# A recurrence layer's round reordered: exponentials ahead of the relus, one norm's moments a round later, x1 right behind the feed-forward sum

### Which function is being tuned?

```python
def _L1_attn_ref(x, ...):
    xn = layer_norm(x, ln1_g, ln1_b)
    xx = token_shift(xn)
    xk = xn * att_mix_k + xx * (1.0 - att_mix_k)
    ...
    k = jnp.einsum('btc,dc->btd', xk, Wk)
    v = jnp.einsum('btc,dc->btd', xv, Wv)
    sr = jax.nn.sigmoid(jnp.einsum('btc,dc->btd', xr, Wr))
    rwkv = sr * wkv(time_decay, time_first, k, v)   # scan over the tokens
    x = x + jnp.einsum('btd,cd->btc', rwkv, Wo)      # x1
    xn2 = layer_norm(x, ln2_g, ln2_b)
    ...
    kf = jnp.square(jax.nn.relu(jnp.einsum('btc,fc->btf', xk2, Wk_ffn)))
    kv = jnp.einsum('btf,cf->btc', kf, Wv_ffn)
    return x + jax.nn.sigmoid(jnp.einsum('btc,dc->btd', xr2, Wr_ffn)) * kv   # out3
...
x = x + _layernorm(_L1_attn_ref(_layernorm(x, axis=-1), ...), axis=-1)
```

### Which lines change?

On ScalarE, exponentials 2 and 3 of the next sequence stand behind the gate's tanh and ahead of all relus, and the last norm of sequence b - 1 is applied behind the squares, not at the start of the round. On VectorE, the moments of the last norm of sequence b - 1 are taken in round b, ahead of the scans; the moments of x of sequence b + 3 come behind the feed-forward sum, and x1 of the next sequence and its moments end the round. out3 has two buffers for this. On GpSimd the product and sum of the denominators come first, then the power, then those of the numerators.

```diff
--- before.py
+++ after.py
@@ -1677,7 +1677,7 @@
         square = sb("square", [P, FCH, TOK])
         tanh_g = sb("tanh_g", [P, TOK])
         kv_gated = sb("kv_gated", [P, TOK])
-        out3 = sb("out3", [P, TILES, C])
+        out3 = [sb(f"out3_{i}", [P, TILES, C]) for i in range(2)]
         yn = sb("yn", [P, TILES, C])
 
         filled = sem("filled")
@@ -1716,52 +1716,54 @@
 
             @block.gpsimd
             def _(pool):
-                def past(b):
-                    pool.wait_ge(exps_done, 4 * b + 3)
-                    pool.wait_ge(scans, 3 * b + 1)
-                    pool.tensor_tensor(past_1[:, :], exps[:, 2, :], denom[:, 0:TOK], ALU.mult)\
+                def past(b, n):
+                    entered, passed, total = ((denom, past_1, sum_1), (numer, past_v, sum_v))[n]
+                    pool.wait_ge(exps_done, 4 * b + 4)
+                    pool.wait_ge(scans, 3 * b + 1 + 2 * n)
+                    pool.tensor_tensor(passed[:, :], exps[:, 2, :], entered[:, 0:TOK], ALU.mult)\
                         .then_inc(past_done, 1)
-                    pool.wait_ge(exps_done, 4 * b + 4)
-                    pool.wait_ge(past_done, 2 * b + 1)
-                    pool.tensor_tensor(sum_1[:, :], past_1[:, :], exps[:, 3, :], ALU.add).then_inc(sums_done, 1)
-                    pool.wait_ge(scans, 3 * b + 3)
-                    pool.tensor_tensor(past_v[:, :], exps[:, 2, :], numer[:, 0:TOK], ALU.mult)\
-                        .then_inc(past_done, 1)
-                    pool.wait_ge(now_v_done, b + 1)
-                    pool.wait_ge(past_done, 2 * b + 2)
-                    pool.tensor_tensor(sum_v[:, :], past_v[:, :], now_v[:, :], ALU.add).then_inc(sums_done, 1)
+                    if n == 1:
+                        pool.wait_ge(now_v_done, b + 1)
+                    pool.wait_ge(past_done, 2 * b + n + 1)
+                    pool.tensor_tensor(total[:, :], passed[:, :], (exps[:, 3, :], now_v[:, :])[n], ALU.add)\
+                        .then_inc(sums_done, 1)
 
                 def add(b):
                     pool.wait_ge(yn_done, 4 * b + 4)
                     xs_ = x[:, bass.ds(4 * b, TILES), :]
                     pool.tensor_tensor(xs_, xs_, yn[:, :, :], ALU.add).then_inc(x_added, 1)
 
-                def body(b, start=False, after=3):
-                    norm_1.take_power(pool, b)
+                def body(b):
+                    after = SEQS - 1 - b
+                    if b >= 1:
+                        norm_3.take_power(pool, b - 1)
+                    if after >= 1:
+                        past(b + 1, 0)
+                    if after >= 2:
+                        first.second_power(pool, b + 2)
+                    if after >= 1:
+                        past(b + 1, 1)
+                    if b >= 2:
+                        add(b - 2)
+                    if after >= 3:
+                        norm_x.take_power(pool, b + 3)
+                    if after >= 1:
+                        norm_1.take_power(pool, b + 1)
+                    if after == 1:
+                        r.norm.take_power(pool, 0)
                     if after == 0:
                         r.split_x(pool, 0, 0)
                         r.norm.take_power(pool, 1)
-                    if after >= 2:
-                        first.second_power(pool, b + 2)
-                    if after >= 1:
-                        past(b + 1)
-                    if not start:
-                        add(b - 1)
-                    if after >= 3:
-                        norm_x.take_power(pool, b + 3)
-                    norm_3.take_power(pool, b)
 
                 first.second_power(pool, 1)
-                past(0)
+                past(0, 0)
+                past(0, 1)
                 norm_x.take_power(pool, 2)
-                body(0, start=True)
-                for b in range(1, SEQS - 3):
+                norm_1.take_power(pool, 0)
+                for b in range(SEQS):
                     body(b)
-                body(SEQS - 3, after=2)
-                body(SEQS - 2, after=1)
-
-                r.norm.take_power(pool, 0)
-                body(SEQS - 1, after=0)
+                add(SEQS - 2)
+                norm_3.take_power(pool, SEQS - 1)
                 add(SEQS - 1)
 
             @block.scalar
@@ -1780,30 +1782,27 @@
                     act.activation(xn2T[:, 1:1 + TOK], x1_bank[:, :], ACT.Identity, scale=w["g2"][:, :],
                                    bias=w["b2"][:, :]).then_inc(xn2T_done, 1)
 
-                def squares(b, after):
+                def squares(b):
                     for f in range(FCH):
-                        if after >= 1 and f in (1, 2):
-                            exponent(b + 1, f + 1)
                         n = b * FCH + f
                         act.wait_ge(f_done, n + 1)
                         act.activation(relu[:, f, :], f_bank[f % 2][:, :], ACT.Relu).then_inc(relu_done, 1)
                         act.wait_ge(relu_done, n + 1)
                         act.activation(square[:, f, :], relu[:, f, :], ACT.Square).then_inc(square_done, 1)
-                        if after == 0 and f == 0:
+                        if b == SEQS - 1 and f == 0:
                             r.exponents(act, 0)
 
                 def gate_g(b):
                     act.wait_ge(gate_projected, b + 1)
                     act.activation(tanh_g[:, :], x1_bank[:, :], ACT.Tanh, scale=0.5).then_inc(tanh_g_done, 1)
 
-                def apply_3(b, first=False):
-                    if not first:
+                def apply_3(b):
+                    if b >= 1:
                         act.wait_ge(x_added, b)
-                    norm_3.apply(act, b, lambda t: yn[:, t, :], lambda t: out3[:, t, :])
-
-                def body(b, start=False, second=False, after=2):
-                    if not start:
-                        apply_3(b - 1, second)
+                    norm_3.apply(act, b, lambda t: yn[:, t, :], lambda t: out3[b % 2][:, t, :])
+
+                def body(b):
+                    after = SEQS - 1 - b
                     if after >= 2:
                         first.apply_x(act, b + 2)
                     if after == 0:
@@ -1815,10 +1814,16 @@
                     else:
                         r.move_xT(act, 0, 0)
                     gate_g(b)
-                    squares(b, after)
+                    if after >= 1:
+                        exponent(b + 1, 2)
+                        exponent(b + 1, 3)
+                    squares(b)
                     if after >= 2:
                         first.scale_xs(act, b + 2)
                         first.move_xT(act, b + 2)
+                    if b >= 1:
+                        apply_3(b - 1)
+                    if after >= 2:
                         gate_r(b + 2)
 
                 act.wait_ge(weights_loaded, weights_count)
@@ -1830,12 +1835,8 @@
                     exponent(0, n)
                 first.move_xT(act, 1)
                 gate_r(1)
-                body(0, start=True)
-                body(1, second=True)
-                for b in range(2, SEQS - 2):
+                for b in range(SEQS):
                     body(b)
-                body(SEQS - 2, after=1)
-                body(SEQS - 1, after=0)
                 act.wait_ge(front.filled, 3)
                 r.move_coef(act, 0, 0)
                 apply_3(SEQS - 1)
@@ -1971,6 +1972,9 @@
                                              op0=ALU.add, op1=ALU.mult).then_inc(gated_done, 1)
 
                 def add_x1(b):
+                    if b >= 1:
+
+                        dve.wait_ge(out3_done, 2 * b)
                     dve.wait_ge(x1_projected, b + 1)
                     dve.scalar_tensor_tensor(out=x1[:, :, :], in0=tiles(x1_bank[:, :]), scalar=0.5,
                                              in1=xs[:, bass.ds(4 * b, TILES), :], op0=ALU.mult, op1=ALU.add)\
@@ -1992,13 +1996,20 @@
                     dve.scalar_tensor_tensor(out=kv_gated[:, :], in0=tanh_g[:, :], scalar=1.0, in1=kv_bank[:, :],
                                              op0=ALU.add, op1=ALU.mult).then_inc(out3_done, 1)
                     dve.wait_ge(out3_done, 2 * b + 1)
-                    dve.scalar_tensor_tensor(out=out3[:, :, :], in0=tiles(kv_gated[:, :]), scalar=0.5,
+                    dve.scalar_tensor_tensor(out=out3[b % 2][:, :, :], in0=tiles(kv_gated[:, :]), scalar=0.5,
                                              in1=x1[:, :, :], op0=ALU.mult, op1=ALU.add).then_inc(out3_done, 1)
 
-                def body(b, after=3):
+                def moments_1(b):
                     add_x1(b)
                     dve.wait_ge(x1_done, b + 1)
                     norm_1.take_moments(dve, b, lambda t: x1[:, t, :])
+
+                def moments_3(b):
+                    dve.wait_ge(out3_done, 2 * b + 2)
+                    norm_3.take_moments(dve, b, lambda t: out3[b % 2][:, t, :])
+
+                def body(b):
+                    after = SEQS - 1 - b
```

(18 more changed lines are left out.)

### Where does the old version spend its time?

How to read it: one execution, slowest core, us unless ns; L and a number is a source line. 1 busy time by engine, 2 the same in 40 slices (tenths; PEclk the granted TensorE clock), 3 DMA queues, 4 the chain that set the end, 5 groups by cost and what they waited for, 6 DMA issues and landing times. The chain is left out here.

```text
span 941.1 us, 17584 instructions
## 1 busy us (share of the span) xinstructions
PE 743.6 (79%) x5888; PEld 534.5 (57%) x5888; DVE 695.7 (74%) x1933; ACT 490.1 (52%) x955; POOL 427.4 (45%) x455
## 2 busy tenths in 40 slices
PE   3497889897846587888657778886599999999993
PEld 1265666675635476676434445554466666666672
DVE  5565887778745988878478888888567787778862
ACT  4243655554533243434335554554487767777771
POOL 7433555555544622223234444443354555445552
PEclk8799999999976799879779998897799999999997
DMA  5414333222040000000000000000000000000003
GB/s 143 92 35 84 70 71 60 55 54 49 5 129 0 1 1 1 0 0 1 0 1 0 1 1 0 1 1 1 1 1 0 1 1 1 0 0 0 1 1 89
DMA packets 31640, 22.47 MB, mean 24 GB/s; under 512 B 6302, under 2 KB 30540, under 8 KB 31564
## 3 DMA queue, kind: packets, MB, share of 16 engines
q1 hardware_dynamic: 31564, 21.50, 10.5%
HBM read 6.41 MB, written 2.10 MB: 9 GB/s over the span
## 5 line engine op out<-in xcount | busy, mean ns | idle before, releaser
L1283 POOL TENSOR_TENSOR re_weighed_low<-re_weighed,re_weighed_high 128x512 fp32r<-128x512 f32 x64 | 86.6, 1354 | 109.3 <-ACT re_weighed_high L1343 107.5
L265 POOL TENSOR_SCALAR_AFFINE_SELECT at_probs<-at_probs 128x512 f32<-128x512 f32 x128 | 81.3, 638 | 103.9 <-ACT at_probs L360 102.8
L580 DVE TENSOR_REDUCE at_neg_max<-bank 128x4 f32<-128x512 f32 x128 | 86.0, 686 | 55.8 <-PE bank L451 54.8
L360 ACT ACTIVATE at_probs<-bank 128x512 f32<-128x512 f32 x128 | 75.8, 595 | 93.0 <-PE bank L477 92.8
L1476 DVE TENSOR_TENSOR re_weighed<-re_hidden,bank 128x512 f32<-128x512 f32 x120 | 81.5, 684 | 57.0 <-ACT re_hidden L1331 44.1
L1331 ACT ACTIVATE re_hidden<-bank,b 128x512 f32<-128x512 f32 x128 | 87.7, 685 | 32.6 <-PE bank L858 30.5
L1343 ACT ACTIVATE re_weighed_high<-re_weighed 128x512 fp32r<-128x512 f32 x120 | 75.3, 628 | 28.2 <-DVE re_weighed L1476 27.2
L1414 PE MATMUL bank<-re_weighed_high,re_high_w 128*128 128x512 f32 x128 | 72.6, 567 | 2.8 <-DVE re_weighed_low L1283 2.4
L856 PE MATMUL bank<-rer_x_high,high_w 128*128 128x512 f32 x128 | 55.5, 433 | 7.9 <-PEq L1715 7.9
L446 PE MATMUL bank<-at_mask,ident_bf 128*128 128x512 bf16 x128 | 51.2, 400 | 12.1 <-DVE at_neg_max L580 8.2
L477 PE MATMUL bank<-at_q_rows,at_k_rows 128*128 128x128 bf16 x512 | 49.6, 221 | 6.3 <-DMA at_q_rows<-at_max_partsT 5.4
(11 more groups left out here) (315 smaller groups left out, 2048.2 us busy)
## 6 DMA issues: line engine op xcount, KB each, us to landing
at_q_rows<-at_q SPq DMA_DIRECT2D x48, 128.0 KB
at_k_rows<-at_k SPq DMA_DIRECT2D x48, 128.0 KB
out<-x_tokens SPq DMA_DIRECT2D x1, 2048.0 KB, 8.7
w<-in_L_ffn_eW SPq DMA_DIRECT2D x2, 960.0 KB
at_q_rows<-at_max_partsT SPq DMA_DIRECT2D x48, 8.0 KB, 2.2
x_tokens<-in_L_attn_x SPq DMA_DIRECT2D x1, 256.0 KB, 2.8
gate<-in_L_ffn_experts_gate SPq DMA_DIRECT2D x1, 256.0 KB, 9.7
up<-in_L_ffn_experts_up SPq DMA_DIRECT2D x1, 256.0 KB, 11.2
```

The lines of the kernel that those rows point to most:

```text
L265: pool.affine_select(out=slot, in_=slot, compare_op=ALU.is_ge, fill=0.0, base=0, pattern=[[0, GROUP], [1, P]], channel_multiplier=-1)\
L360: act.activation(probs[:, n % PROBS, :], key_bank[u % 2][:, :], ACT.Exp, scale=SCALE)\
L580: dve.tensor_reduce(neg_max[:, t, g * GROUP:(g + 1) * GROUP], score_bank[u % 2][:, :].rearrange("p (j k) -> p j k", k=P), AX.X, ALU.max, n ...
L1283: engine.tensor_tensor(weighed_low[:, s, :], source[:, i % HIDDEN, :], weighed_high[:, s, :].bitcast(FP32), ALU.subtract).then_inc(done, 1)
```

### How long did it take before?

| | before |
|---|---|
| time, median of 3 runs (lowest to highest) | 943.62 us (937.04 to 946.2) |
| the profiled execution: its time, its span | 943.07 us, 941.1 us |
| mean granted TensorE clock, share of full speed | 0.908 |
| busy over the span: TensorE matmul, VectorE, ScalarE, GpSimd | 743.6, 695.7, 490.1, 427.4 us |
| first and last x1 of the layer (start) | 484.0, 657.0 us |
| last instruction of the layer (GpSimd adds yn to x) | 680.81 to 682.07 us |

### What did the forecast say?

VectorE was taken to set the pace, with GpSimd as the next limit. From 943.6 us, about 10 us over seven rounds and 1.5 us at the end were subtracted, giving about 932 us, range 925 to 939.

### What happened to the run time?

Faster: a run takes 0.68% less time than it did.

The kernel after takes 936.95 us (median of 20 runs, 930.52 to 940.02), against 944.02 us before (20 runs): 0.9932 of the time before, 95% interval 0.9913 to 0.9952. That is 7 us less, a real gain, but under 1%. (The 943.62 us in the table of before is the median of three of these 20 runs.)

The account below looks back on a forecast made before the run.

Parts of the forecast that it names:

- The cause of the gain: Recurrence rounds: VectorE's wait for the fourth exponential, taken only between the relus, goes away; 2.7 us a round.
- the likeliest class, faster by over 1%: Whole kernel: chance 0.6 of faster by over 1%, against 0.35 within 1% and 0.05 slower.
- The last norm's moments fill the time until the exponentials are there: VectorE: these moments, put ahead of the scans, occupy it until the exponentials arrive, two to three microseconds earlier than before.
- The waits for GpSimd, 1.6 us a round: VectorE's new waits: about 0.5 us before the reciprocal and about 1.1 after it, subtracted from the 2.7 us gain.
- The step behind it: VectorE after the reciprocal: waits about 1.1 us, as GpSimd needs 4.4 us while the reciprocal runs 3.34.
- VectorE's own work: VectorE's fixed list of operations in the rounds: claimed to stay the same under the change.
- Seven rounds, about 10 us: Recurrence layer: a gain of 1.4 us a round, over seven rounds about 10 us in all.
- the lower of the two values: Gain per round: 1.1 us, up to 2 with a shorter power or an old wait of 3.3 us.
- I count 1.5 us: Layer's end: x1 no longer behind two sets of moments, 3 us, some of it returning in the last round; 1.5 gained.

### Why was the prediction right and where it failed?

**The cause of the gain** is the one that the prediction named: VectorE waited for the fourth exponential, which ScalarE took between the relus, 16.0 us in six rounds and 18.4 in all seven, and now takes ahead of them. With this move alone, made in the kernel before, the ratio was 0.9922 (0.9885 to 0.9960), as much as the whole change's 0.9932; with everything but this move it was 1.0013 (0.9990 to 1.0036). Direction, pace-setter (VectorE, busy 23.45 of 25 us after) and range (925 to 939 us, measured 936.95) held. The time of 932 us was 5 us too low, and the likeliest class, faster by over 1%, did not come: 0.7%.

**"The last norm's moments fill the time until the exponentials are there"**: not needed. With the exponentials alone now_v waited for nothing. What the other moves do is trade one wait for others. With the exponentials alone VectorE waits up to 1.57 us a round for the transposed x1, because ScalarE still applies two norms ahead of it; the whole change applies one of them earlier, and then waits for GpSimd.

**The waits for GpSimd, 1.6 us a round**: a little too small, and of another make. The reciprocal waits 0.5 us in five rounds, as said, and 1.9 and 2.0 in the other two. The step behind it was to wait 1.1 us, with GpSimd's power at 1.85 us, as the row had it where it ran beside a scan of VectorE; the power took 1.02 us there and the wait is 0.34. In its place VectorE's own work got longer, which the prediction held to be fixed: the scan numer 1.89 in place of 1.23 us, the product wkv 1.67 in place of 0.69, each beside a GpSimd operation on SBUF. Over the seven rounds the waits for GpSimd grew from 1.3 to 8.5 us and these two operations from 14.1 to 20.9, 2.0 us a round in all. With GpSimd's addition moved away wkv took 0.69 us in every round, and the norm of x1, beside which it then ran, 2.04 in place of 1.1. The Trainium skill, "SBUF — State Buffer", section "SBUF: two separate sides", says that the port pair that VectorE and GpSimd share is "an exclusive lock, not a bandwidth split", taken by a VectorE operation with two SBUF inputs where the GpSimd operation reads SBUF. The trace of the product wkv agrees within 0.14 us: the addition ends at 572.94 us, and the product, 0.69 us long where nothing runs beside it, ends at 573.49, 0.55 later, so it went on about when the addition was done.

**"Seven rounds, about 10 us"**: they gave 10.6, but in this are two sets of moments that only moved to the last round (3.1 us, at 1.5 us a set), which the prediction counted at the end. Without them it is 7.5 us, 1.1 a round: the lower of the two values the prediction weighed (1.1 to 2, it took 1.4). With the exponentials alone, in the order of before, the seven rounds got 8.3 us shorter (173.1 to 164.8), so in these profiles the other moves added nothing to them.

**The step that failed: "I count 1.5 us" gained at the end.** The prediction let half of the 3 us of moved moments come back in the last round. That round got 5.1 us longer (25.05 to 30.15), so that all of the 3.1 us came back, and 2.0 more. The prediction saw that the router's normalization now stands ahead of ScalarE's move of the transposed x1; this cost 1.7 us. Beside the one set of moments that goes there it named no other delay. From the gate's first product to the first relu it took 7.24 us, not 5.35: TensorE, with gaps of 0.42 and 0.20 us at its start, ran at 1.2 GHz for 12 us, not 5.3. From the first relu to the end of the layer 1.5 us more were lost. The Trainium skill, "TensorE: Matmul & The Clock Gate", section "What's actually happening", has a slow clock as the default and activity as what releases it; the trace agrees, with 0.50 of the clock granted until 661 after and 1.00 from 667 before. With the router's moments taken a round earlier there were no gaps, TensorE was at 2.4 GHz within 5.3 us of its start, and the first relu came 11.0 us behind the last x1, against 14.8 after and 11.3 before. The 1.7 us are shown by this; how much of the clock's 1.9 us the gaps cost is not, since with GpSimd's addition moved to the start of its round the gaps stayed and the same stretch took 5.48 us in its profile. Then, with the router's moments early, ScalarE waited 1.94 us for the router's logits, behind the last norm's moments on VectorE and two steps there that GpSimd's work stretched by 1.5 us; with these moments taken before the norm of the last x1 too, which also moved GpSimd's addition, it did not, and the last round took 26.6 us.

**The sum**: 7.5 us in the rounds less 2.0 us at the end (10 and 1.5 gained in the prediction) is 5.5 us, the difference of the layers (220.5 to 215.0) in two profiles; the medians of 20 runs give 7.1.

**What stays open**: whether the other moves cost anything in the kernel's time. In single profiles the seven rounds and the last one together took 198.1 us before, 192.6 with the whole change, 188.9 with the exponentials alone, and 190.1 with the whole change where the router's moments and the last norm's moments are both taken ahead of the last norm of x1. But the ratios of times, 0.9922 with the exponentials alone and 0.9931 with both sets early against 0.9932, do not differ beyond their intervals; the stages ahead of the layer move by up to 4.6 us between profiles, and the moment at which TensorE's clock rises moves the last round by 1 to 2 us.

### What carries over to other kernels?

Where a pacing engine waits for an operation that another engine has ready but keeps behind less urgent work, move that one operation first and measure it alone: here it was the whole gain, and the reordering around it only changed which wait came last. What is moved out of the steady rounds lands in the last one: follow the path there too, with TensorE's clock, which came back later in each of the three profiles here whose work had gaps at its start than in the four without. A busy time that "stays the same" can still grow where GpSimd's work beside it moves, as two operations here did by 6.8 us over seven rounds. Compare profiles stretch by stretch: at the start of this layer the same instructions took 1.5 us more in four profiles than in three, since TensorE's clock rose later.

### What did the runs show of the hardware that was not expected?

- In the last round TensorE's clock rose from 1.2 to 2.4 GHz 3.3, 4.8, 5.3 and 6.0 us after its work began in the four profiles without a gap at the start, and 6.9, 12.2 and 12.5 us after it in the three with gaps of 0.42 to 0.43 and 0.19 to 0.20 us. At the start of the layer it rose after 2.9 us in three profiles and after 6.0 to 6.2 in four, on the same instructions.
- GpSimd's addition of 1.26 us beside VectorE's product made it 1.67 us in place of 0.69, and beside four tensor-scalar operations with one SBUF input each 2.04 in place of 1.1. Beside the reciprocal (3.35 us) GpSimd's sum of 1.26 us cost neither of them anything.
- A scan of VectorE takes 1.23 us, and 1.89 where it starts while GpSimd's product runs; the GpSimd sum behind that product then takes 2.08 us in place of 1.27.
